# GpSimd's low parts by single key tiles, side work on new slots, one square moved between the layers

### Which function is being tuned?

```python
# layer 0
qkv = jnp.einsum('oc,bcn->bon', w_qkv, xf)              # C = 512, N = 1024
attn = jax.nn.softmax(jnp.einsum('bhdn,bhdm->bhnm', q, k) * scale, axis=-1)
out = jnp.einsum('bhnm,bhdm->bhdn', attn, v)
out = jnp.einsum('oc,bcn->bon', w_proj, out)
x = group_norm(out) * gamma + beta + x
# layer 1
h = group_norm(x, norm_w, norm_b)
q, k, v = split(conv1x1(h, qkv_w, qkv_b))
h = jnp.einsum('bhij,bhcj->bhci', softmax(q k * scale), v)
x = x + conv1x1(h, proj_w, proj_b)
```

### What was edited?

GpSimd makes `p_lo` for one key tile of 128x512 at a time where it took two, 126 in a layer where there were 63, and the waits on `p_rest` count by tiles. The tables that deal the side work to slots are changed in many places. In the passage the square of y(0,1) on ScalarE stands right behind the copy of y(0,1), y(2,1) comes before y(1,1), and VectorE's product of (3,1) comes before that of (0,1). The order of `X1_ORDER`, of the halves of h and of the low parts of x is now derived from `X1_STEPS`; it comes out the same. The core of the diff:

```diff
-B_SLOTS = ((5, 12), (0, 10), (0, 12), (0, 11))
+B_SLOTS = ((5, 12), (0, 9), (0, 12), (0, 11))
 SHIFT_B = (12, 10, 12, 11)
-A_SLOTS = ((15, 28), (12, 27), (13, 27))
+A_SLOTS = ((15, 27), (12, 27), (14, 27))
 SHIFT_A = (28, 28, 27)
-TURN_SLOTS = (None, (13, 16), (13, 15), (10, 11))
-V_SLOTS = ((15, 27), (16, 30), (16, 30))
+TURN_SLOTS = (None, (13, 16), (13, 15), (9, 11))
+V_SLOTS = ((15, 30), (17, 30), (16, 30))
 LAST_V_SLOTS = (0, 2)
 HELD = ((0, 1), (1, 1), (2, 0))
 HELD_SLOTS = (14, 28)
-LATE_SUM_SLOTS = {26: (0,), 27: (1,), 28: (2, 3)}
-LATE_DIVIDE_SLOT, LATE_TURN_SLOT = 29, 31
+LATE_SUM_SLOTS = {27: (0,), 28: (1,), 29: (2, 3)}
+LATE_DIVIDE_SLOT, LATE_TURN_SLOT = 26, 30
 PROJ_ORDER = ((2, 0), (3, 0), (1, 0), (0, 1), (1, 1), (2, 1), (3, 1), (0, 0))
-ACT_READS = (("y", 2, 0), ("square", 2, 0), ("y", 3, 0), ("square", 3, 0), ("turn", 1), ("y", 1, 0), ("y", 0, 1),
-             ("y", 1, 1), ("y", 2, 1), ("square", 0, 1), ("y", 3, 1), ("square", 2, 1), ("square", 3, 1), ("y", 0, 0), ("square", 0, 0))
-DVE_READS = (("cross", 2, 0), ("cross", 3, 0), ("turn", 1), ("early",), ("cross", 1, 0), ("cross", 1, 1), ("cross", 0, 1),
-             ("square", 1, 0), ("cross", 3, 1), ("cross", 2, 1), ("square", 1, 1), ("columns", 1), ("cross", 0, 0),
-             ("columns", 0))
+ACT_READS = (('y', 2, 0), ('square', 2, 0), ('y', 3, 0), ('square', 3, 0), ('turn', 1), ('y', 1, 0), ('y', 0, 1), ('square', 0, 1), ('y', 2, 1), ('y', 1, 1), ('y', 3, 1), ('square', 3, 1), ('square', 2, 1), ('y', 0, 0), ('square', 0, 0))
+DVE_READS = (('cross', 2, 0), ('cross', 3, 0), ('turn', 1), ('early',), ('cross', 1, 0), ('cross', 1, 1), ('cross', 3, 1), ('cross', 0, 1), ('square', 1, 0), ('cross', 2, 1), ('square', 1, 1), ('columns', 1), ('cross', 0, 0), ('columns', 0))
...
-EARLY_SLOT = 28
+EARLY_SLOT = 29
...
-X1_BIAS_SLOTS = {2: 0, 4: 1, 6: 2, 8: 3}
-SUM_SLOTS = {2: 0, 4: 1, 5: 2, 7: 3}
+X1_BIAS_SLOTS = {2: 0, 5: 1, 6: 2, 8: 3}
+SUM_SLOTS = {2: 0, 3: 1, 5: 2, 7: 3}
-OPEN_WEIGHT_MAXIMA = {5: 0, 6: 1, 9: 2, 10: 3}
+OPEN_WEIGHT_MAXIMA = {5: 0, 6: 1, 9: 2, 11: 3}
-X_SQUARE_SLOTS = {14: 0, 18: 1, 20: 2, 27: 3}
+X_SQUARE_SLOTS = {14: 0, 18: 1, 22: 2, 28: 3}
...
-WEIGHT_SETS = (((0, 0), (QKV, 0, 2), (18, 20, 22, 24)), ((0, 1), (QKV, 0, 3), (3, 5, 7, 9)), ((0, 1), (QKV, 1, 0), (20, 22, 24, 26)), ((0, 2), (PROJ, 0), (4, 6, 22, 24)), ((0, 2), (QKV, 1, 1), (8, 10, 18, 20)), ((0, 3), (QKV, 1, 2), (5, 8, 10, 13)), ((1, 0), (QKV, 1, 3), (18, 20, 22, 24)), ((1, 2), (PROJ, 1), (4, 6, 22, 24)))
-LOW_SLOTS = (((19, 0), (21, 0), (23, 0), (25, 2)), ((4, 2), (6, 2), (8, 2), (10, 2)), ((22, 1), (23, 2), (25, 2), (27, 2)), ((5, 2), (7, 0), (23, 2), (25, 2)), ((10, 1), (11, 0), (19, 2), (21, 0)), ((8, 2), (11, 2), (12, 2), (14, 2)), ((19, 0), (21, 0), (23, 0), (25, 2)), ((5, 2), (7, 0), (23, 2), (25, 2)))
+WEIGHT_SETS = (((0, 0), (QKV, 0, 2), (18, 20, 22, 24)), ((0, 1), (QKV, 0, 3), (3, 5, 8, 9)), ((0, 1), (QKV, 1, 0), (20, 22, 24, 25)), ((0, 2), (PROJ, 0), (4, 5, 22, 24)), ((0, 2), (QKV, 1, 1), (8, 10, 18, 19)), ((0, 3), (QKV, 1, 2), (5, 6, 10, 13)), ((1, 0), (QKV, 1, 3), (18, 20, 22, 24)), ((1, 2), (PROJ, 1), (4, 6, 20, 24)))
+LOW_SLOTS = (((19, 0), (21, 0), (23, 0), (25, 2)), ((4, 2), (6, 2), (8, 2), (10, 2)), ((22, 1), (23, 2), (25, 2), (26, 2)), ((5, 2), (7, 0), (23, 2), (25, 2)), ((10, 1), (11, 0), (19, 2), (20, 1)), ((8, 2), (11, 2), (12, 2), (13, 2)), ((19, 0), (21, 0), (23, 0), (25, 2)), ((5, 2), (6, 0), (21, 2), (25, 2)))
...
-        POOL_RESTS = ATT // 2 - 1
+        POOL_RESTS = ATT - 2
...
             def low_parts(L):
-                for j in range(POOL_RESTS):
-                    u, mt = (2 * j) // MT, (2 * j) % MT
-                    pool.wait_ge(p_made, L * ATT + 2 * j + 2)
-                    pool.tensor_tensor(p_lo[:, u % 2, mt:mt + 2, :],
-                                       p_f32[:, j % RING, :].rearrange("p (t n) -> p t n", t=2),
-                                       p_hi[:, u % 2, mt:mt + 2, :], ALU.subtract).then_inc(p_rest, 1)
+                for T in range(POOL_RESTS):
+                    u, mt = T // MT, T % MT
+                    pool.wait_ge(p_made, L * ATT + T + 1)
+                    pool.tensor_tensor(p_lo[:, u % 2, mt, :], p_f32[:, T // 2 % RING, half_cols(T % 2)],
+                                       p_hi[:, u % 2, mt, :], ALU.subtract).then_inc(p_rest, 1)
...
                 if q == 0:
-                    pe.wait_ge(p_rest, L * POOL_RESTS + (MT // 2) * (u + 1))
+                    pe.wait_ge(p_rest, L * POOL_RESTS + MT * (u + 1))
...
                 if mt >= MT - 2:
                     pe.wait_ge(p_rest_last, 2 * L + mt - (MT - 2) + 1)
-                elif mt % 2 == 0:
-                    pe.wait_ge(p_rest, L * POOL_RESTS + (MT // 2) * u + mt // 2 + 1)
+                else:
+                    pe.wait_ge(p_rest, L * POOL_RESTS + MT * u + mt + 1)
...
-                if T % 2 == 0 and j >= RING:
-                    act.wait_ge(p_rest, L * POOL_RESTS + j - RING + 1)
+                if j >= RING:
+                    act.wait_ge(p_rest, L * POOL_RESTS + T - 2 * RING + 1)
                 act.activation(p_f32[:, j % RING, half_cols(T % 2)], s[:, :], ACT.Exp, scale=EXP_SCALE)
                 act.activation(p_hi[:, u % 2, T % MT, :], s[:, :], ACT.Exp, scale=EXP_SCALE).then_inc(p_made, 1)
```

More of the change, by code:

```diff
@@ L66 @@
 WARM_NEXT = (11, 60)
-X1_ORDER = ((0, 0), (1, 0), (2, 0), (3, 0), (0, 1), (1, 1), (2, 1), (3, 1))
-X1_STEPS = (("h", 0, 0), ("x1", 1, 0), ("low", 0, 0), ("x1", 2, 0), ("x1", 3, 0), ("low", 1, 0), ("h", 2, 0), ("low", 2, 0),
-            ("x1", 0, 1), ("low", 3, 0), ("x1", 1, 1), ("x1", 2, 1), ("x1", 3, 1))
+X1_STEPS = (('h', 0, 0), ('x1', 1, 0), ('low', 0, 0), ('x1', 2, 0), ('x1', 3, 0), ('low', 1, 0), ('h', 2, 0), ('low', 2, 0), ('x1', 0, 1), ('low', 3, 0), ('x1', 1, 1), ('x1', 2, 1), ('x1', 3, 1))
@@ L70 @@
+X1_ORDER = ((0, 0), *((k, nh) for what, k, nh in X1_STEPS if what == "x1"))
 FROM_PSUM = ((0, 0), (1, 0), (0, 1), (1, 1), (2, 1), (3, 1))
 X1_BIAS_PAIR = 1
-X1_BIAS_SLOTS = {2: 0, 4: 1, 6: 2, 8: 3}
-SUM_SLOTS = {2: 0, 4: 1, 5: 2, 7: 3}
+X1_BIAS_SLOTS = {2: 0, 5: 1, 6: 2, 8: 3}
+SUM_SLOTS = {2: 0, 3: 1, 5: 2, 7: 3}
 LAST_SUM_SLOTS = {29: (0,), 30: (1,), 31: (2, 3)}
 OPEN_WEIGHT_ACTS = {6: 0, 8: 1, 11: 2, 12: 3}
-OPEN_WEIGHT_MAXIMA = {5: 0, 6: 1, 9: 2, 10: 3}
+OPEN_WEIGHT_MAXIMA = {5: 0, 6: 1, 9: 2, 11: 3}
@@ L134, in build_program @@
     X1 = {it: n + 1 for n, it in enumerate(X1_ORDER)}
-    H_MADE = {it: n + 1 for order in (H_BY_ACT, [it for it in X1_ORDER if it not in H_BY_ACT]) for n, it in enumerate(order)}
-    X_LOW = {it: n + 1 for order in (LOW_BY_POOL, [it for it in X1_ORDER if it not in LOW_BY_POOL])
+    H_MADE = {it: n + 1 for order in (sorted(H_BY_ACT, key=lambda it: (it[1], it[0])), [(k, nh) for what, k, nh in X1_STEPS if what == "h"])
+              for n, it in enumerate(order)}
+    X_LOW = {it: n + 1 for order in (LOW_BY_POOL, [(k, nh) for what, k, nh in X1_STEPS if what == "low"])
              for n, it in enumerate(order)}
@@ L590, in x_rest @@
                 pool.wait_ge(*h_ready(k, nh))
-                pool.wait_ge(x_high, NH * CT + X1[k, nh])
+                pool.wait_ge(x_high, NH * CT + nh * CT + k + 1)
                 pool.tensor_tensor(x_lo[:, k, cols], h_f32[:, k, cols], x_hi[:, k, cols], ALU.subtract)\
@@ L1438, in x_rest @@
                 dve.wait_ge(*h_ready(k, nh))
-                dve.wait_ge(x_high, NH * CT + X1[k, nh])
+                dve.wait_ge(x_high, NH * CT + nh * CT + k + 1)
                 dve.tensor_tensor(x_lo[:, k, cols], h_f32[:, k, cols], x_hi[:, k, cols], ALU.subtract).then_inc(x_low, 1)
```

### What does the profiler show before the change?

One profiled execution on the slowest core, in us unless ns is written; L12 is line 12 of the kernel. 1 busy time (PEld: TensorE's weight loads), 2 busy tenths in 40 slices (PEclk: granted clock), 3 DMA queues, 4 the chain that ended last, 5 costly groups with the idle time before them and its releaser, 6 DMA issues.

```text
span 488.6 us, 14635 instructions; the slowest of 8 cores (486.6 to 488.6 us)
## 1 busy us (share of the span) xinstructions
PE 465.7 (95%) x5387; PEld 288.3 (59%) x5387; DVE 326.5 (67%) x602; ACT 384.8 (79%) x722; POOL 304.7 (62%) x170
## 2 busy tenths in 40 slices
PE   7999999999899999899989899989999999999997
PEld 4454666567655666556565446765677556666564
DVE  3888685797669947726576876966764688573044
ACT  4957778889889998995549677889988889979730
POOL 7654577567666787783014565775587667878830
PEclk9999999999999999999989999999999999999999
DMA  7900140010000400200000100200100002000004
GB/s 205 298 18 9 33 134 3 22 24 3 2 1 23 132 2 3 67 2 3 1 1 1 44 1 24 67 2 3 36 9 3 3 23 68 2 4 2 1 24 150
DMA packets 10836, 17.76 MB, mean 36 GB/s; under 512 B 1424, under 2 KB 5776, under 8 KB 10768
## 3 DMA queue, kind: packets, MB, share of 16 engines
q1 hardware_dynamic: 10768, 16.83, 12.1%
HBM read 10.50 MB, written 2.10 MB: 26 GB/s over the span
## 4 chain that ended last, share of the span: by engine, by line
PE 77%; ACT 10%; issue 6%; DVE 3%; DMA 2%; POOL 1%; SPq 1%; ACTq 0%; DVEq 0%; POOLq 0%
PE g_bank L649 19%; PE s_bank L727 10%; PE s_bank L728 9%; PE m_bank L667 7%; PE o_bank L746 5%; PE o_bank L747 5%; PE o_bank L748 5%; ACT p_hi L1032 4%; ACT p_f L1031 4%; PE g_bank L682 3%; PE o_bank L667 2%; PE s_bank L682 2%; PE g_bank L781 2%; PE o_bank L936 2%; DMA x_f<-x 2%
## 5 line engine op out<-in xcount | busy, mean ns | idle before, releaser
L559 POOL TENSOR_TENSOR p_lo<-p_f,p_hi 128x1024 f16<-128x1024 f32 x126 | 270.9, 2153 | 119.7 <-ACT p_hi L1032 119.2
L1031 ACT ACTIVATE p_f<-s_bank 128x512 f32<-128x512 f32 x256 | 155.6, 608 | 46.7 <-PE s_bank L728 42.3
L1032 ACT ACTIVATE p_hi<-s_bank 128x512 f16<-128x512 f32 x256 | 156.2, 610 | 0.0
L1157 DVE TENSOR_REDUCE maxes<-m_bank 128x1 f32<-128x512 f32 x182 | 121.4, 684 | 36.9 <-PE m_bank L667 35.8
L727 PE MATMUL s_bank<-q_a,k_a 128*128 128x512 f16 x256 | 97.1, 379 | 9.0 <-ACT p_hi L1032 5.7
L746 PE MATMUL o_bank<-v,p_hi 128*128 128x65 f16 x960 | 99.2, 194 | 1.6 <-DVE o_pair L1178 0.8
L747 PE MATMUL o_bank<-v,p_hi 128*128 128x64 f16 x960 | 99.4, 193 | 0.0
L748 PE MATMUL o_bank<-v,p_lo 128*128 128x65 f16 x960 | 99.0, 193 | 0.0
L728 PE MATMUL s_bank<-q_b,k_b 128*128 128x512 f16 x256 | 96.9, 378 | 0.0
L746 PEld LDWEIGHTS o_bank<-v,p_hi 128*128 128x128 f16 x960 | 88.4, 97 | 11.5 <-issue 3.9
L747 PEld LDWEIGHTS o_bank<-v,p_hi 128*128 128x128 f16 x960 | 88.0, 99 | 7.2
(11 more groups left out here) (244 smaller groups left out, 755.4 us busy)
## 6 DMA issues: line engine op xcount, KB each, us to landing
w_in<-w_qkv SPq DMA_DIRECT2D x5, 768.0 KB, 7.3
x_f<-x SPq DMA_DIRECT2D x8, 256.0 KB, 7.7
proj_in<-w_proj SPq DMA_DIRECT2D x4, 512.0 KB, 5.7
k_b<-k_a SPq DMA_DIRECT2D x16, 128.0 KB, 2.3
q_a<-q_a SPq DMA_DIRECT2D x16, 128.0 KB, 2.3
out<-y SPq DMA_DIRECT2D x7, 256.0 KB, 2.5
y<-w_qkv SPq DMA_DIRECT2D x2, 768.0 KB, 12.6
w_in<-w_qkv SPq DMA_DIRECT2D x4, 192.0 KB, 5.6
```

The source lines that it names most:

```text
L559: pool.tensor_tensor(p_lo[:, u % 2, mt:mt + 2, :], p_f32[:, j % RING, :].rearrange("p (t n) -> p t n", t=2), p_hi[:, u % 2, mt:mt + 2, :], ...
L1031: act.activation(p_f32[:, j % RING, half_cols(T % 2)], s[:, :], ACT.Exp, scale=EXP_SCALE)
L1032: act.activation(p_hi[:, u % 2, T % MT, :], s[:, :], ACT.Exp, scale=EXP_SCALE).then_inc(p_made, 1)
L1157: dve.tensor_reduce(maxes[:, h, mh, nt:nt + 1], m[:, :], AX.X, ALU.max).then_inc(max_read, 1)
```

### How long did it take before?

| what | before |
|---|---|
| median of 3 runs | 490.33 us (490.13 to 490.35) |
| the profiled execution | 490.14 us; span of its slowest core 488.6 us, of the others 486.6 to 488.2 us |
| TensorE (PE) busy | 465.7 us, 95% of the span |
| ScalarE (ACT) busy | 384.8 us, 79% |
| VectorE (DVE) busy | 326.5 us, 67% |
| GpSimd (POOL) busy | 304.7 us, 62% |
| chain of work that ended last | PE 77%, ACT 10%, issue 6%, DVE 3%, DMA 2% |

### What was expected?

The prediction took TensorE to bound both stretches of attention where the change acts. From 490.3 us it took 0.7 us for the passage and 0.5 us for rhythm and slots, giving 489.1 us, range 486.9 to 490.8.

### What happened to the run time?

Run time went down by 0.86%.

The changed kernel takes 486.12 us (median) where the kernel before takes 490.23 us: the ratio is 0.9914, with a 95% interval of 0.9897 to 0.9932. In some executions, whatever the kernel, the cores of half the chip run at a lower clock and the time is some per cent longer; the ratios leave these out.

The account below looks back on a forecast made before the run.

Parts of the forecast that it names:

- the 0.7 us of the passage: Between the layers: a 0.63 us square moved into ScalarE's 0.97 us hole brings the second layer about 0.7 us earlier.
- TensorE bounds attention, and new slots can win at most its idle rest: Attention, both layers: TensorE's matmuls stay the same, so new slots win at most its idle 6.9 and 4.9 us.
- The finer rhythm removes some 1 us of waits: Attention: GpSimd's single tiles finish the first half about 1 us earlier, removing some 1 us of waits, partly on the path.
- rhythm and slots together give 0.5 us: Attention: single tiles plus side work dealt anew into TensorE's gaps were counted at 0.5 us together.
- The strongest way to the other side: Attention's dense slots: GpSimd falls behind, 30 units lose 0.08 us each, 2.4 us in all, giving 491.5 us; slower: chance 0.14.

### Why was the prediction right or wrong?

The direction was right, and so were the 0.7 us of the passage as the length of one core's path. The size was not: 1.2 us were forecast and 4.1 us came (ratio 0.9914, 0.9897 to 0.9932), below the range of 486.9 to 490.8 us. Both terms of the sum were too small. Single tiles and new slots, put at 0.5 us together, gave 1.6 us on the old reads (ratio 0.9967, 0.9949 to 0.9986). The new reads, put at 0.7 us, gave another 2.6 us on top of them (0.9914 against 0.9967).

The main cause of the first is that GpSimd's single tiles and the new slots work only together. On the old reads the median core's span of 487.06 us became 490.32 us with the new slots alone, 486.56 us with the single tiles alone and 485.44 us with both; the ratios of the times are 1.005, 1.003 (0.9984 to 1.0077) and 0.9967. The main cause of the second is the clock of the slowest core, which the new reads keep up. How the 4.1 us divide depends on the order in which the parts are added: put in first, the new reads gave about 1 us (0.998, 0.9956 to 1.0005).

*"TensorE bounds attention, and new slots can win at most its idle rest."* This held. On core 2 TensorE's idle time in the two layers' attention fell from 6.9 to 5.1 us and from 5.5 to 4.3 us. What the step did not count is that the new slots also bring work into that idle time: four transposes of 0.27 us in each layer, which stood after its last score before.

*"The finer rhythm removes some 1 us of waits, and only part of that is on the path; rhythm and slots together give 0.5 us."* This is the step that failed. The rhythm was priced by the waits that name low parts, 2.7 us of ScalarE and 0.3 us of TensorE, and those waits are not what it changes. First, 1.9 of the 2.7 us were one wait on core 5, the slowest and the one read, which also had a stall of its own there; core 1 of the same execution had 0.8 us in three waits, and with single tiles alone these rose to 3.9 us while attention became shorter. Second, a part of the cost of pairs hides under VectorE's name. While GpSimd ran a pair's subtraction for 2.13 us, a split of weights on VectorE that takes 0.55 us alone took up to 2.46 us, and ended some 0.4 us after GpSimd's instruction; a maximum and a division then came late, and TensorE's wait (0.84 us at one place of the first layer) was put down to the division. With single tiles no split was longer than 1.54 us. The rows give the shortest, median and longest of the largest group of splits on core 1 (ns): before, with single tiles alone, and with the whole change.

```profile
L1115 DVE SCALAR_TENSOR_TENSOR w_lo<-w_in,w_hi x24: 544/555/2462, 4.3 to 318.2; 128x384 f16<-128x384 f32 x24
L1114 DVE SCALAR_TENSOR_TENSOR w_lo<-w_in,w_hi x24: 545/780/1537, 4.8 to 318.5; 128x384 f16<-128x384 f32 x24
L1111 DVE SCALAR_TENSOR_TENSOR w_lo<-w_in,w_hi x24: 542/558/1515, 4.5 to 315.6; 128x384 f16<-128x384 f32 x24
```

All forty splits of a core together took 35.5 us before, 36.3 us with the single tiles alone, 39.3 us with the new slots alone and 31.5 us with both (medians of the cores). So single tiles by themselves make the longest stop shorter and not the sum; the new slots shorten the sum, but only beside single tiles. VectorE's busy time fell by 7 us with the whole change and by 1 us with the single tiles alone.

The Trainium skill has this in "SBUF — State Buffer", section "Who interferes with whom": a VectorE instruction with two inputs from SBUF takes its second one through a read port that it shares with GpSimd, and whoever comes second stands still for the whole of the other's instruction. By that rule a split held up by a pair should end one own duration or so after it, at most at 2.13 plus 0.55 us for a split of 0.55 us, and the trace agrees: on core 1 the held splits ended 0.41 to 0.56 us after GpSimd's instruction, the longest of the kernel before took 2.46 us, and the longest of the new slots with pairs 2.66 us (with 0.69 us of its own). GpSimd's operations in pairs were such instructions, and the forecast treated them as costing GpSimd alone.

On top of this the slots were counted as almost nothing. With the new ones it matters how soon the last low part is there: when the changed kernel's GpSimd waited for both tiles of a pair and then did them one by one, the time rose from 486.12 to 490.02 us (ratios to the kernel before 0.9914 and 0.9986), 1.53 us in each layer's attention by the median core. The same slots with whole pairs lost another 3.05 us in the first layer, where most weights are split. So with these slots the early low part and the short instruction each carry microseconds in that layer. (The short instructions also free half a ring buffer sooner; that was not tried apart.) On the old slots the rhythm was worth 0.98 us of attention, about what the forecast had given as its ceiling; how much of that comes from the shorter stops of VectorE and how much from earlier low parts was not tried apart either.

*"The passage gives 0.7 us."* The size was right on a core at full clock: with the new reads alone it went from 51.77 to 51.05 us. What the step left out, and so the second that failed, is the clock: the sum took the time to follow one core's path at full clock. Before the late columns TensorE had two gaps, 0.73 and 1.11 us; after them the granted clock fell to its lower level (1.2 GHz) on some cores, here on core 3 of the kernel before and not on core 1 (windows; the clock is the third number from the end):

```profile
244.00:248.00 4.00, 2.89 (x17) 2.17 (x18) 2.95 (x25) 0.72 (x2) 1.06 (x1) 0.73 0.01 4
248.00:252.00 4.00, 4.00 (x32) 3.36 (x31) 3.46 (x17) 0.88 (x2) 1.01 (x1) 0.84 0.00 0
...
244.00:248.00 4.00, 2.90 (x27) 2.64 (x28) 2.99 (x28) 0.54 (x2) 1.06 (x1) 1.00 0.02 4
248.00:252.00 4.00, 4.00 (x37) 3.36 (x35) 3.48 (x15) 1.11 (x2) 1.01 (x1) 1.00 0.00 0
```

With the new reads one gap of 0.96 us is left. Counted over all compared executions, each with eight core spans, the mean clock of a core was under 0.9985 in 127 of 288 core spans of the kernel before, in 44 of 80 of the changed kernel with the old reads, and in 0 of 24 of the changed kernel; with the new reads alone it was 1 of 48, with the new reads and single tiles on the old slots 11 of 80. A fall cost its core some 0.35 us in the passage, and 1.5 us or more where it came later, at the opening of the second layer. The time is that of the slowest of eight cores, so a fall on any of them can set it: with the old reads put back into the changed kernel, the median core's span was 485.44 us for 483.83, but the slowest core's had a median of 487.5 us for 484.5.

*"The strongest way to the other side: GpSimd falls behind."* It did not. Its low parts took 294 us for 271, and on core 1 ScalarE waited 3.2 us for it where it had waited 0.8 us; attention became shorter all the same, by 0.88 and 0.54 us in the two layers.

On the median core's span the gain is 3.2 us (487.06 to 483.83): 0.7 us from the reads, 0.98 us from the rhythm in attention, and some 1.4 us from the new slots beside the single tiles, with 0.1 us left over. Of these 1.4 us only 0.44 us shows in the stages of attention (192.14 and 190.11 us with the single tiles alone, 191.95 and 189.86 us with the whole change). The rest shows where the four transposes of each layer left: 0.43 us in the passage of a core at full clock (51.76 us before, 51.33 us with the old reads put back, and as much with the new slots alone) and 0.5 us after the last score. These are not sums that hold by themselves: with the new reads and single tiles on the old slots the kernel stayed at the time of before (1.0005, 0.9959 to 1.005) though its median core was 1.15 us faster, because in four of ten executions the clock of one core fell so far that they took 494 to 495 us.

In the profiled executions the clock fell at the opening of the second layer in three kernels, all with single tiles: alone, with the new reads, and with the new slots on the old reads. It did not fall there in the kernels with pairs, nor in the changed kernel, with or without the wait for both tiles. Why is not settled; the wait ahead of it, 0.7 to 0.8 us, is there in all of them.

### What carries over to other kernels?

Price a change of an engine that shares something with a neighbour by the neighbour's durations too: compare the shortest and the longest of one instruction, and look at what ran beside the longest. A table of slots tuned for one rhythm can't be judged under another, so test the two together and apart before calling either of them useless. Where the slowest of several cores counts, look at the granted clock of every core around TensorE's gaps: here a hole of 0.7 us in one core's path cost 2.6 us in the time of the slowest core.

### What did the runs show of the hardware?

A split of weights on VectorE, which reads two inputs from SBUF, took up to 2.46 us for 0.55 us beside a subtraction of GpSimd. It works both ways: a single-tile subtraction of GpSimd, 1.16 us in the median, took 1.53 us at 96.5 us of the changed kernel's core 1, where a split had begun at 96.46 us. VectorE's instructions of the same kind with one of the two tensors in PSUM (64x512, for the low parts of queries and keys) showed no such thing: all 416 in the kernel before took 0.73 to 0.76 us, also the 128 that began while GpSimd's subtraction ran.

TensorE's clock fell on some cores and not on others in the same execution, after the same gaps of 0.73 and 1.11 us, to half; with the rhythm alone one core stayed there from 271 to 288 us. The windows of that core show TensorE busy throughout at the lower clock (the third number from the end):

```profile
268.00:272.00 4.00, 2.89 (x27) 1.91 (x28) 3.22 (x6) 2.97 (x5) 1.99 (x3) 0.91 0.54 125
272.00:280.00 8.00, 8.00 (x38) 3.35 (x35) 4.43 (x7) 1.68 (x3) 2.69 (x4) 0.50 0.01 3
280.00:288.00 8.00, 8.00 (x19) 2.23 (x19) 2.24 (x4) 4.34 (x8) 4.93 (x5) 0.50 0.00 0
```

In slot 23 of the first layer the kernel before took 1.99 us on five cores and 2.72 to 3.27 us on the other three. While the weights of the second layer were being loaded, the DMA records of those three show a packet of instructions (16 KB) starting at 68.0 to 68.2 us, where the five have it between 64.2 and 66.8 us. The profile names nothing that TensorE waited for there. In the changed kernel the slot took 1.71 us on the two cores whose packet started at 65.8 and 66.1 us, and 1.82 to 2.64 us on the six where it started at 67.1 to 67.7 us. That the late instructions were the cause is argued from this order alone; it was not tried. The stall counts in the time: in the profiled execution of the kernel before, core 5, the slowest, had 1.28 us of it.
